# A gated-attention and expert kernel: a second decay table in chunk order, and another order of the first steps of attention

## The diff under test

A second table, and the order on four engines.

What it does:

- A second DRAM table `lbc_scr` holds the same three parts by part, chunk, head and token. `store_exponents` issues a second DMA for each part, of the same bytes from the same tile. `load_exponents` reads `lbc_scr` instead of `lb_scr`; `dL` is still loaded from `lb_scr`. SP waits for all three new stores before the first `load_exponents`, and ACT waits for them before attention.
- SP stores part 2 of the decays ahead of the keys of group 2, not behind.
- The last nine pieces of projection come in the order (5,0) (5,1) (6,1) (7,1) (5,2) (6,0) (6,2) (7,0) (7,2) instead of group by group, on PE, ACT and in the counts of `drained`.
- POOL spreads queries and values of steps 0 and 1 first, then makes both `kd`, then the decayed query of step 0 and the first scatter. From step 2 on the scatter in step n is that of chunk n-1, and the last one comes after the loop.
- The late piece of values for group 7 goes to bank 7 and behind the state update and second exponents of step 0; DVE drains it after the first state update of step 0. PE waits only for group 6 before the state update.
- DVE waits for the key stores after `um` of step 0, just ahead of its first `scores`.

```diff
         def late_bank(g):
-            return 5 + g - NEARLY
+            return (5, 7)[g - NEARLY]
+        TURNS = [(g, t) for g in range(NGRP - 3) for t in range(3)] + [
+            (NGRP - 3, 0), (NGRP - 3, 1), (NGRP - 2, 1), (NGRP - 1, 1), (NGRP - 3, 2),
+            (NGRP - 2, 0), (NGRP - 2, 2), (NGRP - 1, 0), (NGRP - 1, 2)]
...
-                                 lb_scr[:, :, cs, s * SUB:(s + 1) * SUB]
+                                 lbc_scr[:, bass.ds(cs, 1), :, s * SUB:(s + 1) * SUB].rearrange("p o h i -> p (o h) i")
...
                 sp.dma_start(lb_scr[p].rearrange("h (g c) t -> c h g t", c=CG),
                              lbS[:, p, :].rearrange("p (g t) -> p g t", t=P)).then_inc(S["lb_moved"], 16)
+                sp.dma_start(lbc_scr[p].rearrange("(g c) h t -> (c h) g t", c=CG),
+                             lbS[:, p, :].rearrange("p (g t) -> p g t", t=P)).then_inc(S["lbc_moved"], 16)
...
             store_keys(1)
+            store_exponents(2)
             store_keys(2)
-            store_exponents(2)
             store_keys(3)
             load_exponent_rows()
+            sp.wait_ge(S["lbc_moved"], 16 * NLBDMA)
             for b in range(2):
                 load_exponents(chunk(0, b), b)
...
+            for n in range(2):
+                pool.wait_ge(S["drained"], piece_of(n * NGRP // 2, 2) + 1)
+                spread_queries(n)
+                spread_values(n)
+            pool.wait_ge(S["sdec"], 1)
+            for n in range(2):
+                decayed_keys(n)
+            grown_queries(0)
+            scatter(0)
+            pool.wait_ge(S["drained"], NPIECE)
+            for n in range(2, NCH):
+                if n == 3:
+                    pool.wait_ge(S["late_v"], NGRP - NEARLY)
+                spread_queries(n)
+                decayed_keys(n)
+                spread_values(n)
+                grown_queries(n - 1)
+                scatter(n - 1)
             grown_queries(NCH - 1)
+            scatter(NCH - 1)
...
-            for v in range(4):
-                dve.wait_ge(S[f"k_out{v}"], 16 * (NGRP // 4))
+            late_values(NEARLY)
...
+                        if n == 0:
+                            for v in range(4):
+                                dve.wait_ge(S[f"k_out{v}"], 16 * (NGRP // 4))
                         scores(0)
                         scores(1)
...
+                        if n == 0:
+                            late_values(NEARLY + 1)
...
-                        for g in range(NEARLY, NGRP):
-                            by_tokens(g, late_bank(g), 2).then_inc(S["late_piece"], 1)
-                        pe.wait_ge(S["late_v"], NGRP - NEARLY)
+                        by_tokens(NEARLY, late_bank(NEARLY), 2).then_inc(S["late_piece"], 1)
+                        pe.wait_ge(S["late_v"], 1)
...
                     exponents(1)
+                    if known and n == 0:
+                        pe.wait_ge(S["elb_first"], 1)
+                        by_tokens(NEARLY + 1, late_bank(NEARLY + 1), 2).then_inc(S["late_piece"], 1)
                 if has(2):
+                    if known and n == 2:
+                        pe.wait_ge(S["late_v"], NGRP - NEARLY)
```

More of the change, by code:

```diff
@@ L124, in build @@
 def build(nc, x, wqkv, wo, wrf, delta, nw, w13, w2, const, dleft, dright, out,
-          k_scr, lb_scr, elb_scr, xsort):
+          k_scr, lb_scr, lbc_scr, elb_scr, xsort):
     dleft, dright = dleft.bitcast(BF16), dright.bitcast(BF16)
@@ L308, in chunk @@
             return ((b - k) % 2) * CPB + i + (b - k) // 2
-        EARLY = 0
         def piece_bank(i):
@@ L316, in late_bank @@
         def late_bank(g):
-            return 5 + g - NEARLY
+            return (5, 7)[g - NEARLY]
+        TURNS = [(g, t) for g in range(NGRP - 3) for t in range(3)] + [
+            (NGRP - 3, 0), (NGRP - 3, 1), (NGRP - 2, 1), (NGRP - 1, 1), (NGRP - 3, 2),
+            (NGRP - 2, 0), (NGRP - 2, 2), (NGRP - 1, 0), (NGRP - 1, 2)]
         def piece_of(g, t):
-            return NEARLY + 3 * g + t
+            return NEARLY + TURNS.index((g, t))
         def split_weight(j, part):
@@ L513, in _ @@
             pool.wait_ge(S["slots"], 1)
-            for n in range(EARLY):
-                scatter(n)
             pool.wait_ge(S["ident_in"], 16)
@@ L532, in spread_values, with spread_queries @@
                                  ).then_inc(S["pool_v"], 1)
-            for n in range(NCH):
+            def spread_queries(n):
                 b, c = n % 2, chunk(n // 2, n % 2)
[L536 to L539, removed]
                 wait(pool, S["pe_a"], n - 1)
@@ L542, in _, with decayed_keys @@
                                    cc("hsel").unsqueeze(2).broadcast_to([P, HQ, P]), ALU.mult).then_inc(S["pool_qb"], 1)
-                if n == 0:
-                    spread_values(n)
-                    pool.wait_ge(S["sdec"], 1)
+            def decayed_keys(n):
+                b, c = n % 2, chunk(n // 2, n % 2)
                 wait(pool, S["pe_u"], n - 1)
@@ L644, in _ @@
             act.activation(lbT, PS[:, 0, :], ACT.Copy).then_inc(S["lbT_sb"], 1)
-            for g in range(1, NGRP):
-                for t in range(3):
-                    query_key(g, t)
+            for g, t in TURNS[3:]:
+                query_key(g, t)
             act.wait_ge(S["suffix_sb"], 1)
@@ L708, in _ @@
             act.wait_ge(S["lb_moved"], 16 * NLBDMA)
+            act.wait_ge(S["lbc_moved"], 16 * NLBDMA)
             act.wait_ge(S["slots"], 1)
@@ L901, in _, with late_values @@
             dve.tensor_copy(dec[:], PS[:, 0, 0:NCH * NS]).then_inc(S["tot_sb"], 1)
-            for g in range(NEARLY, NGRP):
+            def late_values(g):
                 dve.wait_ge(S["late_piece"], g - NEARLY + 1)
@@ L1049, in project @@
                 wait(pe, S["drained"], i - 3 if i < 8 else i - 4)
-                g, t = (i, 2) if i < NEARLY else divmod(i - NEARLY, 3)
+                g, t = (i, 2) if i < NEARLY else TURNS[i - NEARLY]
                 pe.wait_ge(S["xl_ready"], g + 1)
@@ L1332 @@
     args.append(nc.dram_tensor("out", (TOK + NBLK * BW, D), F32, kind="ExternalOutput").ap())
-    for n, shape, dt in (("k_scr", (NCH, P, P), F32), ("lb_scr", (3, H, NCH, P), BF16),
+    for n, shape, dt in (("k_scr", (NCH, P, P), F32), ("lb_scr", (3, H, NCH, P), BF16), ("lbc_scr", (3, NCH, H, P), BF16),
                          ("elb_scr", (NCH, H, P), F32),
```

## The computation

```
xn = layernorm(x)                                  # x: 2 x 2048 x 128
q = silu(xn @ Wq.T); k = silu(xn @ Wk.T); v = xn @ Wv.T
lf = cumsum(log_sigmoid(xn @ Wf.T + delta))        # in chunks of 128 tokens, 16 heads
for each chunk:                                    # 16 chunks for each of 2 sequences
    o_inter = (q * exp(lf)) @ S
    A = (q @ k.T) * exp(lf_i - lf_j)   (i >= j)
    o = o_inter + A @ v
    S = exp(tot) * S + (k * exp(tot - lf)).T @ v
attn = rmsnorm(o) * norm_weight @ Wo.T
moe  = expert 0 for all tokens + the best of experts 1..7 for each token, by gates
out  = x + attn + moe
```

## The kernel as it stood

| | us |
|---|---|
| median of 3 runs | 357.61 |
| the runs | 358.35, 355.13, 357.61 |
| the profiled execution | 359.55 |
| its span in the trace | 357.7 |

### Profiler output for the unedited kernel

How to read it: one execution, slowest core, us unless ns; L and a number is a source line. 1 busy time by engine, 2 the same in 40 slices (tenths; PEclk the granted TensorE clock), 3 DMA queues, 4 the chain that set the end, 5 groups by cost and what they waited for, 6 DMA issues and landing times.

```text
span 357.7 us, 14239 instructions
## 1 busy us (share of the span) xinstructions
PE 320.8 (90%) x5230; PEld 266.6 (75%) x5230; DVE 263.4 (74%) x581; ACT 218.5 (61%) x474; POOL 243.6 (68%) x292
## 2 busy tenths in 40 slices
PE   0699998799979989999989999999999988999960
PEld 0699765476656666767778999999899977999950
DVE  5993571599969988778837999978777774777730
ACT  1455987366646554544565777566677874777740
POOL 6342162589979989999939999910177774777773
PEclk9999999699999999999999999999999998999996
DMA  8688066223444212122170111112155442454432
GB/s 230 230 294 263 3 171 177 64 64 98 136 106 132 80 47 69 51 73 73 44 239 21 43 33 30 29 44 60 47 65 67 61 62 38 63 74 61 38 32 22
DMA packets 45673, 31.62 MB, mean 88 GB/s; under 512 B 10918, under 2 KB 43302, under 8 KB 45318
## 3 DMA queue, kind: packets, MB, share of 16 engines
q1 hardware_dynamic: 37686, 22.68, 23.2%
q0 software_dynamic: 7504, 7.95, 12.7%
q10 hardware_dynamic: 432, 0.28, 0.3%
HBM read 18.10 MB, written 12.79 MB: 86 GB/s over the span
## 4 chain that ended last, share of the span: by engine, by line
PE 79%; POOL 6%; issue 4%; ACT 2%; DMA 1%; DVE 1%; POOLq 0%; ACTq 0%; DVEq 0%; SPq 0%
PE PS L1024 76%; POOL out L576 4%; POOL small L561 2%; PE PS L1068 1%; DMA k_scr<-C 1%; PE PS L1205 1%; POOLq L127 0%; POOL rows L564 0%; ACT F L727 0%; ACT L700 0%; POOL x_sb L567 0%; ACT C L717 0%; DVE C L926 0%; DVE F L971 0%; DVE F L977 0%
## 5 line engine op out<-in xcount | busy, mean ns | idle before, releaser
L576 POOL DMA_INDIRECT out<-F,ids x44 | 68.3, 1552 | 49.9 <-DVE ids L961 30.1
L1024 PE MATMUL PS<-C 64*32 64x64 f32 (+3 forms) x2816 | 84.5, 268 | 8.0 <-issue 5.5
L1024 PEld LDWEIGHTS PS<-C 64*32 64x32 f32 (+3 forms) x2816 | 57.9, 119 | 33.0 <-issue 21.2
L971 DVE TENSOR_TENSOR F<-F,PS 128x512 f32<-128x512 f32 x76 | 51.4, 685 | 21.2 <-PE PS L1024 15.4
L1024 PE MATMUL PS<-C,W 128*128 128x256 f16 (+1 forms) x534 | 64.0, 277 | 3.3 <-DVE C L965 2.3
L1024 PEld LDWEIGHTS PS<-C,W 128*128 (+1 forms) x534 | 53.1, 100 | 11.1 <-issue 4.3
L727 ACT ACTIVATE F<-PS 128x512 f32<-128x512 f32 x76 | 45.4, 598 | 25.9 <-PE PS L1024 19.6
L977 DVE TENSOR_TENSOR F<-F 128x512 f16<-128x512 f32 x76 | 52.5, 707 | 4.6 <-ACT F L732 2.2
L732 ACT ACTIVATE F<-F 128x512 f16<-128x512 f32 x76 | 47.0, 629 | 13.0 <-DVE F L971 10.0
L673 ACT ACTIVATE C<-PS 128x512 f32<-128x512 f32 x64 | 38.1, 595 | 25.3 <-PE PS L1024 19.8
L1024 PE MATMUL PS<-xh,W 128*128 (+1 forms) x256 | 44.6, 273 | 0.7 <-ACT rows L704 0.4
(11 more groups left out here) (135 smaller groups left out, 565.0 us busy)
## 6 DMA issues: line engine op xcount, KB each, us to landing
F<-w SPq DMA_DIRECT2D x8, 512.0 KB
xsort<-C POOLq DMA_DIRECT2D x1, 2860.0 KB, 9.0
C<-xsort SPq DMA_DIRECT2D x22, 130.0 KB
x_sb<-x SPq DMA_DIRECT2D x8, 256.0 KB, 5.1
k_scr<-C SPq DMA_DIRECT2D x8, 256.0 KB, 2.9
C<-k_scr SPq DMA_DIRECT2D x32, 64.0 KB
out<-x_sb SPq DMA_DIRECT2D x16, 128.0 KB, 1.8
C<-elb_scr SPq DMA_DIRECT2D x30, 64.0 KB, 2.1
```

Of the source, the lines that this page charges most:

```text
L576: pool.indirect_dma_start(out, bass.IndirectOffsetOnAxis(ap=ids[:, k:k + 1], axis=0), ysb[:, n % 2, t, :], None, compute_op=ALU.add).then_ ...
L971: dve.tensor_tensor(silu[:, half, :], silu[:, half, :], PS[:, 3 + 4 * half, :], ALU.mult).then_inc(S["f_h"], 1)
L1024: return pe.matmul(out_, lhsT, rhs, start=start, stop=stop)
```

## On the chip

Faster: a run takes 0.87% less time than it did.

| | before | after |
|---|---|---|
| median, us | 357.83 | 354.26 |
| executions | 20, from 355.13 to 360.80 | 20, from 352.73 to 358.49 |
| the profiled execution, us | 359.55 | 354.57 |
| its span, us | 357.7 | 352.8 |
| mean granted clock of its span | 0.977 | 0.986 |

The ratio is 0.9913, with a 95% interval from 0.9885 to 0.9940: the changed kernel is 0.9% faster, some 3.1 us. In each ratio of this document the executions more than 1.5% above the fastest of the same kernel are left out on both sides, so a ratio may differ from the quotient of two medians.

A forecast was written before the change was run, and what follows sets the result against it. The prediction took the eighth key store's landing near 60 us, then the lower clock and later DVE, to bound the kernel. Its terms, -0.34 + 0.1 + 0 = -0.24 us, gave 357.4 us, range 354.2 to 359.7.

The forecast's parts named there:

- What bounds the kernel: Near 60 us the eighth key store's landing at 62.82 sets the end; the lower clock follows; later DVE binds.
- The sum: All terms together: -0.34 + 0.1 + 0 = -0.24 us, median 357.4 us.
- DVE's wait: In step 0, `um` runs before the key stores' landing is waited for, so `scores` start sooner: a gain of 0.34 us.
- rival (a): Behind step 0 the clock doesn't fall, as PE has dense work later in the gap: 2.0 us, 355.4 us; chance 0.18.
- The `dR` loads keep 48 runs of 128 bytes and their issue time, 0 within 0.1 each.: SP's loads of decay rows take as long to issue from the new table as before: 0 within 0.1 each.
- SP and the second table: Waiting for `lbc_scr` makes the first `dR` load and the key stores behind it later: +0.1 us, bounds -0.4 and +1.2.
- Rival (c): SP is held by the second table's slow stores, so `dR`, last key store and drains slip: 359.5 us; chance 0.13.
- PE and DVE in step 0: One late piece fewer ahead of the state update brings it about 0.7 us sooner, before the key stores land: 0, bound +0.7.
- Rival (b): Near 60 us key stores land 1.3 us sooner and the clock stays up, worth 2.4 us: 353.7 us; chance 0.12.
- The order of pieces: At projection's end, group 7's keys drain four pieces sooner, but no store waited for them: 0, bound +0.3 us.
- POOL: Scatters one step later land before ACT writes the rows: 0, bound +0.9 us in each of five steps, +4.5.
- Rival (d): Beside the weight loads the scatter is too late for ACT: 2.2 us, 359.7 us; chance 0.07.

The follow-up runs named there:

- experiment eight: Changed kernel with DVE's wait for the key stores back ahead of `um` of step 0: 355.85 us, ratio to before 0.9907.
- experiment one: Changed kernel with `dR` rows read from the old table `lb_scr`, the new table still stored and waited for: 356.47 us, ratio to before 0.9972.
- experiment three: Changed kernel without the second table; `lb_scr` gets an unused 17th head and `dR` reads it: 354.29 us, ratio to before 0.9921.
- experiment four: Changed kernel with both late pieces of values ahead of the state update of step 0, as before: 357.33 us, ratio to before 0.9997.
- experiment seven: Changed kernel with the last nine pieces in their old order, measured again on another chip: 354.92 us, ratio to before 0.9919.
- experiment twelve: Changed kernel with one padded table, early loads for step 2 and POOL's scatter of chunk n back in turn n: 353.80 us, ratio to before 0.9883.
- both -2.8: Kernel before with the second table and the split of the late pieces of values alone: 355.65 us, ratio to before 0.9922.
- experiment two: Kernel before with only the second table, its stores, loads and waits and SP's order: 356.25 us, ratio to before 0.9979.
- nine: Kernel before with 24 matmuls of unused product in PE's hole ahead of step 1: 361.20 us, ratio to before 0.9994.

## Review

### Why the prediction was right in sign and wrong in size

- **What bounds the kernel.** Right: the key store that lands last, the hole on PE and the lower clock behind it. All of the gain came from there. Steps behind 76 us kept their length, apart from the three stands in before's own profile.
- **The sum, -0.34 + 0.1 = -0.24 us.** The sign came out right by luck: the one term that was a gain, DVE's wait, is worth 0 (experiment eight), and the gain came from a term that stood at 0 and from rival (a). By its own signs the prediction was wrong twice: the train of key stores starts at 55.15, 1.3 us off the 56.49 that its +0.1 gives, and the clock stayed up.
- **The step that failed: "The `dR` loads keep 48 runs of 128 bytes and their issue time, 0 within 0.1 each."** They took 0.30 us each and not 0.70 (experiments one and three). Four of them lie ahead of the train of key stores: -1.68 us where the sum had 0. The row was there: 0.75 us for 6 KB beside 0.32 us for the `dL` load of the whole table. It should have been asked why.
- **SP and the second table, +0.1, bounds -0.4 and +1.2.** Measured +0.54 at the first `dR`, within the bounds. The new stores are not like key stores: two issues took 1.77 and 0.86 us, and the key stores beside them landed after 3.3 to 4.5 us, against 2.5 to 3.2. The train still began 1.24 us sooner, since the 1.68 came off, and its four issues took 2.43 us against 2.51. Rival (c) was right in its mechanism at half its price, and outweighed.
- **DVE's wait behind um, -0.34.** The size was read rightly, for a wait that no longer ended last: with the key stores early it is worth 0 (experiment eight). In experiment one, where they are late again, `um` does run ahead of the landing.
- **PE and DVE in step 0, "this gains 0".** It rested on the key stores' landing at 62.82. As that came forward, the second piece and its drain came to lie on the path: 0.87 us (experiment four). The second drain did cost nothing, as forecast: 0.20 us of idle time are left ahead of `um` of step 1.
- **Rival (a), the clock.** Its mechanism, its place and its 2.0 us were right, the chance of 0.18 too small. Rival (b) took the same clock at 2.4 us, without the limit that DVE sets in (a); at 2.0 its time is 354.1 us and not 353.7. The forecast held the clock's fall for given as holes of 1 to 2 us remain. They do remain; what changed is that dense matmuls lie between them, and then the clock stayed up in 16 of 20 executions. In others it still fell, as in the trace of experiment eight. That no row showed such a case was said, and it was reason for a chance near a half.
- **The order of pieces, 0.** Right in time (experiment seven). ACT stood 0.95 and 0.37 us for its slots, above the bound of 0.3, and did not quite catch up: its last drain ended at 58.22 and not at 57.83, which no later row on the path waited for. Step 0's first scores did start later, at 58.76 and not at 57.95, but not for ACT: they waited for the first rows and keys of SP's later loads, with the old pieces too (58.91).
- **POOL.** The scatter in time: each of its waits was forecast as at most 0.9 us in five steps, 4.5 in all, taken as 0. ACT waited 4.1 us in five, the longest 1.6, above its bound, and taking these waits away gained nothing that could be measured (experiment twelve). Rival (d) is out at its price of 2.2 us.
- **The two together.** Table alone -0.8 us by its ratio, both -2.8, and the late split without early loads (experiment one) -1.0. Each has an interval of some 1.3 us on either side. The two parts seem worth more together, and the count of clocks says why: it takes an early path and a filled hole for the clock to stay up at all often.

### What to carry to other kernels

Price a moved DMA by its issue time as well as its bytes, and when one row of the queue takes twice what its neighbours do, find out why before calling it unchanged: it may shift all that is queued behind it. Near a fall of the clock, a small piece of useful work that is moved into PE's hole can be worth more than its own length. But one trace doesn't tell: neither the longest hole nor the busy time of the stretch decided it here, so take many executions of both kernels and count how often the clock stays up. Once a wait goes, go through every "covered by" of the sum again, for each was worked out against that wait.

### What was not expected of the hardware

- A DMA of 48 runs of 128 bytes took 0.698 us to issue when part and head of the source fell into one dimension and those of the destination did not, and 0.303 us when neither did, at the same distance of 8 KB between runs (experiment three). That the merging is the cause was argued from what is left once the distances between heads and between parts are ruled out, and not tried on its own.
- Holes of similar length, and other clocks: PE waits 1.19 us ahead of 68.23 in after and 1.29 us ahead of 68.24 in experiment two. The clock stays at 1.00 in the first and falls to 0.50 in the second; PE's busy time between 62 and 64 us is 1.46 and 0.79 us. In experiment eight the wait is 1.25 us ahead of 68.33, the busy time 1.46 us as in after, and the clock falls to 0.50.
- At the lower clock small matmuls which kept PE busy for 2.00 of 2.00 us, from 70 to 72 us in experiments two and nine, did not raise it at once.
- The mean clock of one and the same kernel (before) varied between the 70 executions from 0.962 to 0.983, and 4.4 us of its time with it. What sets it in an execution was not found.
